# One phase for the RWKV branch of a two-layer decoder, in eight slots per 512 tokens

## The edit

One phase, `phase_rwkv`, replaces `post2`, `rin`, `rwkv` and `rout`. It is written out without loops: 12 rounds of eight slots, a round for each of the eight blocks of 512 tokens and four to fill and drain. In round i the core works on block i (one quad of heads in each slot, `scores`, `weigh`, `values`), while the expert sum and normalisation work on block i + 2 (a), mixing and projections on i + 1 (b), the head normalisation, gate and output projection on i - 1 (d), and residual, normalisation and split on i - 2 (e). Values, gate, core outputs and residual stay in SBUF; receptance and key parts still go through DRAM, now per batch. Three PSUM banks (`work`) are used in turn by all products other than the core's, in the order of the table `order`. The head mean is taken away by a product with a centring matrix, the head norm's inverse root is GpSimd's power of 64 elements per partition in place of ScalarE's root and VectorE's refinement, and the affine step of the norm moves into a ScalarE copy. The decay product is one VectorE instruction for two heads (2 x 384) in place of 256 and 128 for one. The context's keys are now split by GpSimd in the cross phase, at the first four pairs of each batch, and the window phase loads the context's rows and spreads them itself. The diff, cut to its core:

```diff
+            def spread(g):
+                pool.wait_ge(v_set, 1)
+                pool.wait_ge(v_loaded, 16 * (g + 1))
+                if g >= 2:
+                    pool.wait_ge(batch_done, 2 * g - 1)
+                nc.gpsimd.tensor_copy(v[:, g % 2].rearrange("p t (h c) -> p t h c", c=32)[:, :, :, 0:DH],
+                                      vx[:].rearrange("p t (h c) -> p t h c", c=DH)).then_inc(v_spread, 1)
...
+            for n in range(B):
+                buf = n % 2
+                for p in range(PAIRS):
+                    m = n * PAIRS + p
+                    pool.wait_ge(rsum_done, m + 1)
+                    nc.gpsimd.tensor_tensor(probs[:, p % 2], probs[:, p % 2],
+                                            rsum[:, p % 2].unsqueeze(2).broadcast_to([P, 4, S]), ALU.mult)\
+                        .then_inc(scaled, 1)
+                    if p == 0:
+                        pool.wait_ge(loaded[buf], n // 2 * 32 + 32)
+                        if n >= 2:
+                            pool.wait_ge(c_stored[buf], n // 2 * 6 * 16)
+                        nc.gpsimd.tensor_copy(c_parts[:, buf, 0], c[:, buf]).then_inc(c_step, 1)
+                    if p == 1:
+                        pool.wait_ge(c_step, 3 * n + 1)
+                        nc.gpsimd.tensor_tensor(c_rest[:], c[:, buf], c_parts[:, buf, 0], ALU.subtract).then_inc(c_step, 1)
+                    if p == 2:
+                        pool.wait_ge(c_step, 3 * n + 2)
+                        nc.gpsimd.tensor_copy(c_parts[:, buf, 1], c_rest[:]).then_inc(c_step, 1)
+                    if p == 3:
+                        pool.wait_ge(c_step, 3 * n + 3)
+                        nc.gpsimd.tensor_tensor(c_parts[:, buf, 2], c_rest[:], c_parts[:, buf, 1], ALU.subtract)\
+                            .then_inc(c_split, 1)
...
+        order = ((("br", 1, 0), ("br", 1, 1)), (("dc", -1, 0), ("dc", -1, 1), ("bk", 1, 0)), (("bk", 1, 1),),
+                 (("bv", 1, 0), ("bv", 1, 1)), (("bg", 1, 0), ("dx", -2, 0), ("dx", -2, 1)),
+                 (("bg", 1, 1), ("at", 2, 0), ("at", 2, 1)), (("dt", -1, 0), ("dt", -1, 1)),
+                 (("do", -1, 0), ("do", -1, 1)))
...
+            def load_batch(n):
+                s = n % 2
+                sp.wait_ge(batch_done, max(n - 1, 0))
+                sp.wait_ge(parts_stored, 16 * 8 * (n // 2 + 1))
...
+            def store_parts(g, m):
+                sp.wait_ge(lo_done, 4 * g + m + 1)
+                dims = slice((m % 2) * (DH // 2), (m % 2 + 1) * (DH // 2))
+                for half in range(2):
+                    sp.dma_start(qk_parts[2 * g + half, m // 2, :, dims].rearrange("a d h n -> (d h) a n"),
+                                 parts[:, m, :, half * S:(half + 1) * S].bitcast(F32)).then_inc(parts_stored, 16)
...
+            for i, s, q in steps():
+                a, b, c, e = i + 2, i + 1, i, i - 2
+                if s == 1 and ok(c):
+                    load_batch(2 * c + 1)
+                if s == 2 and ok(e):
+                    sp.wait_ge(x4_done, e + 1)
+                    sp.dma_start(x_out[e * BLK:(e + 1) * BLK, :].rearrange("(t p) c -> p t c", p=P), xo[:])\
+                        .then_inc(x4_stored, 16)
+                if s == 2 and ok(b):
+                    store_parts(b, 0)
+                    store_parts(b, 1)
+                if s == 3 and ok(b):
+                    store_parts(b, 2)
+                if s == 4 and ok(b):
+                    store_parts(b, 3)
+                if s == 5 and ok(b):
+                    load_batch(2 * b)
+                if s == 6 and ok(e):
+                    sp.wait_ge(xlo_done, e + 1)
+                    for part in range(3):
+                        sp.dma_start(q_parts[e, part].rearrange("(k d) h n -> (d h) k n", k=KD),
+                                     xparts[:, part].bitcast(F32)).then_inc(xparts_stored, 16)
+                if s == 7 and ok(a + 1) and a >= 0:
+                    sp.wait_ge(x3_done, a + 1)
+                    sp.dma_start(r3[:], x_in[(a + 1) * BLK:(a + 2) * BLK, :].rearrange("(t p) c -> p t c", p=P))\
+                        .then_inc(x_loaded, 16)
...
+            def scores(q, pair):
+                n, j = divmod(q, QUADS)
+                if 2 * q + pair - 1 > 0:
+                    pe.wait_ge(att_done, 2 * q + pair - 1)
+                for h2 in range(2):
+                    h = 4 * j + 2 * pair + h2
+                    for kt in range(2):
+                        mm = nc.tensor.matmul(t_ps[:, 2 * pair + h2, (0, S)[kt]:(S, WIDE)[kt]],
+                                              k6[0:ROWS, n % 2, h, kt * P:(kt + 1) * P],
+                                              q6[0:ROWS, n % 2, h, kt * P:S], start=True, stop=True)
                 mm.then_inc(t_done, 1)
...
+            for i, s, q in steps():
+                a, b, c, d, e = i + 2, i + 1, i, i - 1, i - 2
+                if ok(c):
+                    if s % 4 == 0:
+                        pe.wait_ge(loaded[s // 4], 16 * NPIECE * (c + 1))
+                    scores(q, 0)
+                    scores(q, 1)
+                if s == 0 and ok(b):
+                    receptance_or_key("br", 0, b, 0)
+                    receptance_or_key("br", 0, b, 1)
+                if s == 1 and ok(d):
+                    centred(d, 0)
+                    centred(d, 1)
+                if s == 1 and ok(b):
+                    receptance_or_key("bk", 1, b, 0)
+                if s == 2 and ok(b):
+                    receptance_or_key("bk", 1, b, 1)
+                if s == 3 and ok(b):
+                    value(b, 0)
+                    value(b, 1)
+                if s == 4 and ok(b):
+                    gate(b, 0)
+                if s == 4 and ok(e):
+                    pe.wait_ge(x4_done, e + 1)
+                    for k in range(KD):
+                        turn("dx", e, k, xo)
+                if s == 5 and ok(b):
+                    gate(b, 1)
+                if s == 5 and ok(a):
+                    pe.wait_ge(x3_done, a + 1)
+                    for k in range(KD):
+                        turn("at", a, k, x3[:, a % 4])
+                if s == 6 and ok(d):
+                    pe.wait_ge(yn_done, d + 1)
+                    for k in range(KD):
+                        turn("dt", d, k, yc)
+                if s == 7 and ok(d):
+                    project(d, 0)
+                    project(d, 1)
+                if 0 <= q - 1 < 8 * G:
...
+            def weigh(q):
+                for pair in range(2):
+                    dve.wait_ge(t_done, 2 * q + pair + 1)
+                    if q >= 2:
+                        dve.wait_ge(pv_done, q - 1)
+                    h = 4 * (q % QUADS) + 2 * pair
+                    nc.vector.tensor_tensor(att[:, q % 2, 2 * pair:2 * pair + 2], t_ps[:, 2 * pair:2 * pair + 2, 0:WIDE],
+                                            weight[:, h:h + 2], ALU.mult).then_inc(att_done, 1)
...
+            for i, s, q in steps():
+                a, b, c, d, e = i + 2, i + 1, i, i - 1, i - 2
+                if ok(c):
+                    weigh(q)
+                if s == 0 and ok(e):
+                    add_residual(e)
+                    statistics(e, r4, summed4, stats4, stats4_done, mv4, mv4_done)
+                if s == 1 and ok(b):
+                    split(b, 0)
+                    split(b, 1)
+                    blend(b, 2)
+                if s == 2 and ok(b):
+                    split(b, 2)
+                if s == 2 and ok(a):
+                    add_experts(a)
+                if s == 3 and ok(b):
+                    split(b, 3)
+                    blend(b, 3)
+                if s == 3 and ok(d):
+                    dve.wait_ge(squared, 2 * d + 2)
+                    nc.vector.tensor_reduce(sqs[:], heads(sq[:]), axis=AX.X, op=ALU.add).then_inc(sqs_done, 1)
+                if s == 4 and ok(a):
+                    statistics(a, r3, summed3, stats3, stats3_done, mv3, mv3_done)
+                if s == 5 and ok(e):
+                    for k in range(KD):
+                        dve.wait_ge(xhi_done, 2 * e + k + 1)
+                        if e:
+                            dve.wait_ge(xlo_done, e)
+                        nc.vector.tensor_tensor(xrest[:, k], work[:, bank("dx", e, k)], xparts[:, 0, k], ALU.subtract)\
+                            .then_inc(work_free[bank("dx", e, k)], 1)
+                if s == 5 and ok(d):
+                    dve.wait_ge(gpow, 2 * d + 2)
+                    dve.wait_ge(work_free[bank("dc", d, 1)], uses("dc", d, 1))
+                    dve.wait_ge(work_free[bank("dc", d, 0)], uses("dc", d, 0))
+                    nc.vector.tensor_tensor(heads(yc[:]), heads(yc[:]),
+                                            grstd[:].unsqueeze(2).broadcast_to([P, TPB * H, DH]), ALU.mult)\
+                        .then_inc(yn_done, 1)
+                if i == -1 and s == 6:
+                    decay_weights()
+                if s == 7 and ok(a):
```

(188 more changed lines are left out.)

909 lines of the change are left out of this document (322 added, 587 removed).

## The computation

```python
x = _layernorm(x + _L0_ffn_ref(...))           # two chosen experts per token, rows gathered and summed
# _L1_attn_ref, by chunk of 64 tokens
xx = jnp.pad(x, ((0, 0), (1, 0), (0, 0)))[:, :Tv] - x
xk = x + xx * time_maa_k                       # the same for v, r, g
r, k, v = xr @ Wr.T, xk @ Wk.T, xv @ Wv.T      # split in heads
g = gelu(xg @ Wg.T)
att = rc @ kc
yc = att * Wmat @ vc + rc @ state * wb         # Wmat: powers of the decay below the diagonal, u on it
new_state = ws * state + kc * wk @ vc
yn = (y - mean) / jnp.sqrt(var + EPS) * ln_w + ln_b    # per token and head
out = yn * g @ Wo.T
x = _layernorm(x + out)
x = _layernorm(x + _L1_xattn_ref(x, ctx_1024, ctx_1024))   # window attention with context keys and values
```

## The kernel as it stood

| What | us |
|---|---|
| median of three runs | 3610.7 (3605.75 to 3617.12) |
| the profiled execution's own time | 3602.86 |
| its span | 3601.1 |
| busy in the span: PE, weight loads, DVE, ACT, POOL | 2788.0, 2044.6, 1663.1, 1148.8, 924.3 |

### Its profile

One profiled execution on the slowest core, in us unless ns is written; L12 is line 12 of the kernel. 1 busy time (PEld: TensorE's weight loads), 2 busy tenths in 40 slices (PEclk: granted clock), 3 DMA queues, 4 the chain that ended last, 5 costly groups with the idle time before them and its releaser, 6 DMA issues. The chain is left out here.

```text
span 3601.1 us, 55883 instructions
## 1 busy us (share of the span) xinstructions
PE 2788.0 (77%) x19202; PEld 2044.6 (57%) x19202; DVE 1663.1 (46%) x3499; ACT 1148.8 (32%) x2871; POOL 924.3 (26%) x1260
## 2 busy tenths in 40 slices
PE   8577756999999979679999914935544288874998
PEld 4344444777777758669999912512223266653444
DVE  3466653555555543420000035644559466654555
ACT  2477613545454530022222101211111067751000
POOL 5322232333333322121111164411124322221000
PEclk9799988999999989679999956965666699986999
DMA  7666452111010126645555455698954455636110
GB/s 249 143 117 114 90 173 95 36 34 35 33 35 33 35 74 220 212 142 179 187 177 186 164 159 175 226 196 205 205 151 132 121 107 107 113 83 206 35 52 30
DMA packets 291561, 456.53 MB, mean 127 GB/s; under 512 B 34744, under 2 KB 209728, under 8 KB 286752
## 3 DMA queue, kind: packets, MB, share of 16 engines
q1 hardware_dynamic: 233168, 379.55, 39.1%
q10 hardware_dynamic: 51712, 56.63, 4.8%
q0 software_dynamic: 6480, 17.70, 1.6%
HBM read 305.98 MB, written 147.78 MB: 126 GB/s over the span
## 5 line engine op out<-in xcount | busy, mean ns | idle before, releaser
L1042 POOL TENSOR_TENSOR cross_probs<-cross_probs,cross_rsum 128x1024 f32<-128x1024 f32 x128 | 242.2, 1893 | 534.2 <-DVE cross_rsum L1022 534.2
L1977 PEld LDWEIGHTS moe_hT_ps<-moe_xgT,moe_w 128*128 128x128 f32 x2272 | 267.6, 194 | 5.6 <-issue 2.0
L1977 PE MATMUL moe_hT_ps<-moe_xgT,moe_w 128*128 128x128 f32 x2272 | 268.2, 277 | 1.4 <-ACT moe_xgT L2022 1.4
L2157 DVE COPY moe_y<-moe_y_ps 128x256 f32<-128x256 f32 x71 | 30.1, 425 | 494.2 <-PE moe_y_ps L1988 494.2
L1988 PE MATMUL moe_y_ps<-moe_w,moe_hT 128*128 x1136 | 257.0, 379 | 0.6 <-DVE moe_y L2157 0.6
L968 ACT ACTIVATE cross_probs<-cross_s_ps,cross_nmax 128x256 f32<-128x256 f32 x512 | 235.1, 474 | 3.6 <-DVE cross_nmax L1016 3.6
L2270 PE MATMUL ffn_y_ps<-ffn_w,ffn_xt 128*128 128x512 f32 x512 | 234.4, 612 | 2.4 <-issue 2.3
L1988 PEld LDWEIGHTS moe_y_ps<-moe_w,moe_hT 128*128 128x128 f32 x1136 | 210.3, 190 | 26.6 <-issue 1.0
L2030 ACT ACTIVATE moe_hT<-moe_hT_ps 128x512 f32<-128x512 f32 x142 | 84.8, 597 | 407.0 <-PE moe_hT_ps L1977 407.0
L1016 DVE TENSOR_REDUCE cross_nmax<-cross_s_ps 128x2 f32<-128x512 f32 x256 | 164.9, 686 | 56.1 <-PE cross_s_ps L897 56.1
L1004 DVE COPY cross_probs_T<-cross_pT_ps 128x512 f32<-128x512 f32 x256 | 164.8, 685 | 40.9 <-PE cross_pT_ps L908 40.9
(11 more groups left out here) (258 smaller groups left out, 6055.5 us busy)
## 6 DMA issues: line engine op xcount, KB each, us to landing
moe_w<-in_w_T SPq DMA_DIRECT2D x79, 1024.0 KB, 5.0
scratch_x<-post_xo ACTq DMA_DIRECT2D x32, 512.0 KB, 3.4
scratch_cross_T<-cross_o_sb SPq DMA_DIRECT2D x128, 128.0 KB, 1.7
post_o<-scratch_cross_T SPq DMA_DIRECT2D x8, 2048.0 KB, 10.3
scratch_qk_parts<-qkv_parts SPq DMA_DIRECT2D x32, 384.0 KB, 2.6
post_x<-scratch_x SPq DMA_DIRECT2D x24, 512.0 KB, 6.1
scratch_qk_parts<-rin_parts SPq DMA_DIRECT2D x32, 384.0 KB, 2.5
scratch_y_sorted<-moe_y SPq DMA_DIRECT2D x71, 128.0 KB, 1.7
```

What stands on the lines that cost most here:

```text
L1042: nc.gpsimd.tensor_tensor(probs[:, s], probs[:, s], rsum[:, s].unsqueeze(2).broadcast_to([P, 4, S]), ALU.mult)\
L1977: mm = nc.tensor.matmul(hT_ps[:, j % 2, c, f * P:(f + 1) * P], w1[:, j % W1_BUFS, k, (4 * c + f) * P:(4 * c + f + 1) * P], xgT[:, j % 2, k ...
```

## Measured

Change in run time: -3.8%.

The changed kernel took 3475.8 us (median of four runs, 3470.9 to 3481.7) against 3613.9 us (four runs) for the kernel before: a ratio of 0.9619, 95% interval 0.9592 to 0.9646, or 138 us less.

The account below looks back on a forecast made before the run. The prediction took transfers to hold the old core; fused, eight rounds of 56 us (448) plus 125 for filling, decay weights and draining make 573 in place of 766, 193 less, so 3418 us, between 3345 and 3500.

Parts of the forecast that it names:

- the old core is held by transfers: In the old linear core, transfers rather than engines set the time; DMA share 0.87, with no engine filling the four phases.
- ScalarE's 183 us of waiting for the stores of its outputs: Old core: ScalarE's output copy waited 183.1 us for stores, cited as a sign that transfers hold the core.
- rounds of 56 us: Fused phase: engines near 40 us, tied by semaphores and three PSUM banks, take 56 us a round; eight take 448.
- 125 us around the eight rounds: Fused phase: filling, decay weights and draining take 125 us beside the eight rounds.
- The work per block: Fused phase, per block of 512 tokens: TensorE 42 us, DVE 36, GpSimd 42, transfers 37.
- GpSimd's power of 64 elements for the head norm: Fused phase, on GpSimd: some 13 us per block if it grows with the elements, from 1.05 us for four.
- a risk: Fused phase: one slot's in-order waits, including the power's, don't overlap; round 82 us, kernel 3625; slower by over 0.3%: chance 0.04.
- the window phase stays within some microseconds: Window phase, second layer's attention: its length changes by no more than some microseconds.
- the term of the four phases: Four old phases become one fused phase: 573 us in place of 766, 193 us less.
- The split of the context's keys in the cross phase: Cross phase: GpSimd's new splitting of the context hides in its idle time; no size given.

## Afterwards

### Why the time came out so

The kernel became 138 us faster (3613.9 to 3475.8), and two large terms with opposite signs make up most of it. Four phases of 773.9 us became one of 562.7, 211 us less; the window phase behind them (the second layer's window attention) went from 367.7 to 453.9 us, 86 us more. That is 125 us less in the two profiled executions, whose spans differ by 121; the rest to 138 is scatter between executions.

**Main cause of the gain: stages that each left the engines idle now overlap.** The work of TensorE, DVE, ScalarE and GpSimd adds up to 1186 us in the four old phases (372, 435, 123 and 256) and to 1127 us in the fused one (349, 310, 148 and 320). That is 5% less work in 27% less time: of the four engines 1.5 were busy at once on average, and now 2.0. TensorE is busy 73% of the time while the linear core runs, with a granted clock of 0.85, where the old core had 59% and 0.64.

What made room for the overlap is in part argued, since the fused phase also moves 63 MB where the old phases moved 136. Adding 34 MB of useless transfers to the fused phase changed its length by 0.4 us, so its length is not set by its transfers as it stands. All 73 MB were not put back. By an estimate from the traces, the old transfers filled the DMA engines for 503 us (a share of 0.65 of 774 us), which would be a share of 0.89 of 563 us, as high as in the old core (0.87). The prediction said that the old core is held by transfers and took ScalarE's 183 us of waiting for the stores of its outputs as a sign. Leaving these stores out shortened the old phases by 31 us and no more, so most of that wait was not on the path; but the DMA share of that core rose from 0.87 to 0.95, so the claim itself was not refuted. DVE's work fell by 126 us as well (one weighing of 768 elements at 949 ns for four instructions that took 1386 ns together; mean, root and its refinement moved away or dropped). How the 211 us divide between overlap, fewer bytes, less work and three barriers fewer was not isolated.

**The length of the fused phase came out near, in part by luck.** The forecast had rounds of 56 us for a block of 512 tokens and 125 us around the eight rounds, 573 us in all. Measured were rounds of 52 us, so 415 us for the eight, and 148 around them, 563 us: two misses of 33 and 23 us in opposite directions. The work per block was sized well: TensorE 42 us forecast and 43.6 measured (349/8), DVE 36 and 38.7 (310/8), GpSimd 42 (its terms as given add up to 41) and 40.0 (320/8). The old phases were taken as 766 us and are 774 on the measure used here, so this term came out at 211 where 193 was forecast.

**GpSimd's power of 64 elements for the head norm was expected at about 13 us and took 10.58.** The forecast scaled it from 1.05 us for four elements; a strict proportion would be 16.8, so the 13 has no sum behind it. It was counted as work of GpSimd, and that the rest of a round waits for it was named only as a risk. With a product in its place (0.32 us) the kernel took 3428.1 us, 48 less, and the fused phase 45.7 less: each round of the changed kernel pays some 6 us for it, since GpSimd works in order and the next block's scale and shift come behind.

**The step that failed: "the window phase stays within some microseconds".** It was taken that loading the context's rows and spreading them by head on GpSimd (1.04 us for each of eight groups; before, they came already spread from DRAM) would disappear in its idle time. The work did; the wait didn't. The load of the rows was put in the queue behind four pieces of q and k and landed 17.9 us after its issue (median), while GpSimd, already at the spread, could not split the maxima on which TensorE's next products wait. GpSimd stood there 101.0 us in six times and 7.9 in one, and TensorE's waits for the maxima went from 32.0 to 110.2 us. With the load alone moved ahead of the pieces, it landed in 6.1 us, GpSimd's waits for it were gone, TensorE's were 35.3 us, the window phase took 375.6 us and the kernel 3394.7. With the spread alone moved to a later pair, it was 401.0 and 3422.5 us. With this part of the change alone in the kernel before, that one took 3688.2 us instead of 3611, and its window phase 442.4. The Trainium skill, "DMA: Bandwidth & Descriptors", section "Queues, rings and completion order", says that on each DMA engine the descriptors of a queue are consumed in ring order. The traces agree: the same load landed 17.9 us after issue behind four pieces and 6.1 us ahead of them.

**The net.** The forecast was 3418 us, in a range of 3345 to 3500, and 3475.8 is in it, but not for the reason given: the gain was 138 us and not 193. Of the 55 us between, the forecast didn't have the 86 us that the window phase lost, the term of the four phases gave back 18, and the other 13 lie in the rest of the program and in scatter. With the load moved ahead the kernel is at 3394.7 us.

**The split of the context's keys in the cross phase** was taken to hide in GpSimd's idle time, and nearly did: the stretch of that phase's output copies grew by 1.6 us of 734.

### What to carry to other kernels

When work moves to an engine with idle time, ask not only how long it takes but what it waits for there: GpSimd, in order, stood at that wait, and what it does for TensorE stood with it. Issue the load of such an operand ahead of the bulk loads in the same queue, or put the operation so late that the load has landed; here the first gave 81 us and the second 53. A sum of waits is not what their removal is worth: 183 us of waiting for stores were worth 31, as other transfers filled the same time. Phases that each leave their engines half idle are worth overlapping, here together with a cut of the bytes that they hand to each other through DRAM.

### What the runs showed of the hardware

GpSimd's power took 1.05 us for 4 elements per partition in the old phases and 10.58 us for 64, some 0.16 us for each further one by these two sizes; the product of the same 64 operands took 0.32 us. In the fused phase the power of four took 1.30 us in the mean.

Some GpSimd instructions took longer in the fused phase. The cast of 128x512 to bfloat16 took 610 ns (609 to 616) in the old phase and 932 ns (609 to 1074) in the fused one, and the subtraction behind it 1155 and 1346 ns (medians). DVE's mix of the same shape took 746 and 742 ns in the median, but at most 752 in the old phase and up to 2712 in the fused one. DVE was busy 64% of the time in both (89.45 of 139 us, 264.57 of 415), so its share of busy time alone does not tell them apart. What lengthened them was not isolated.
